# Issuing attention scores and another tile's maxima scores in turns on four row groups, in a gated attention and expert block

## The chip, the cores and the metric

The kernel runs on one core of a Trainium2 chip. The metric is the device time of one execution in microseconds. The engines are TensorE (PE; its weight loads are PEld), VectorE (DVE), ScalarE (ACT), GpSimd (POOL) and SyncE (SP, which issues the transfers). Each works through its own queue in order and waits on semaphores for the others.

## The reference, cut to what matters

```
x = x + tanh(g_xattn) * attention(layernorm(x), ctx)     # 8 tiles of 128 x 128, 16 heads of 8
x = x + tanh(g_ffn)   * experts(layernorm(x))

attention: q = x Wq + bq; k, v = ctx Wkv + bkv
           softmax(q k^T / sqrt(8)) v, heads joined, then Wout and bout
experts:   gates = softmax(x Wg); the two largest, normalised, weigh 8 experts
           each: h = x W1[e] + b1[e]; a, b = halves of h; (a * sigmoid(b)) Wo + bo
```

## The kernel before

There are T = 8 tiles of 128 rows. After a front part (loads, first norm, projections) a loop over slots i = 0 to 7 is written out by hand for every engine. In slot i tile i is scored, tile i-1 is weighted with its values, and tiles i-2 and i-3 go through the output projection, the second norm and the router. FIRST_PAIR_SLOT is 5: from then on each slot also does two pairs of experts, and a loop over the remaining pairs follows. In earlier slots keep_busy (L1074 to L1076) puts filler matmuls of 512 columns on TensorE, whose results nobody reads; FILL says how many.

The scores of a tile are made twice. max_scores(t, half) (L924) makes them with queries on the partitions, for the row maxima that VectorE takes (maxima, L673, its reduction at L680). The maxima are turned on TensorE (maxima_turned), copied by ScalarE and brought by a transfer into a row of q_stack, so that scores(t, half) (L951), which has the keys on the partitions, comes out with the maximum subtracted; ScalarE then takes the exp (L474). q_stack and k_stack hold 4 groups of 32 partitions, HG = 4 head slots in each. A half tile uses two of the four groups: for each g the loop issues one product per group b, of 32 rows by 128 columns:

```
for g in range(HG):
    for b in range(2):
        r = slice(GP * (2 * half + b), GP * (2 * half + b + 1))
        last = mm(ps[:, SCB + b, P * g:P * (g + 1)], k_stack[r, g, t, :], q_stack[r, g, t, :],
                  start=True, stop=True)
```

So half 0 works on row groups 0 and 1 and half 1 on 2 and 3. Scores write PSUM banks 2 and 3 (SCB), max_scores of tiles from 2 on write banks 0 and 1 (MXB). scores(t, half) waits for the exp before it (act_probs), and for half 0 for the maxima row (row_loaded). max_scores(t, half) waits for the maximum before it (dve_maxima), since both use the same banks, and for the first tile of a batch (tiles 0, 2 and 4) for the transfers that stack its keys and queries.

The rest of a slot, by the names that the prediction uses: weighted (L978) multiplies the probabilities by the values; values_turned and attended (VectorE) normalise the heads; attended_turned (L995) turns the result and attended_out (ScalarE, L499) copies it; attention_out (L999) is the output projection; residual (VectorE, L700 to L704) adds it to x and takes the statistics; second_norm is GpSimd's (L379, L386), second_norm_turned TensorE's; x_high and x_low split the result, logits and route make the gates. On the side the expert weights are prepared, one or two experts a slot: GpSimd's w1_centred (L353), ScalarE's w1_high (L517), GpSimd's w1_low (L358). On GpSimd second_norm stands ahead of w1_centred in a slot; on ScalarE w1_high stands last in a slot, ahead of the next exp.

Of the kernel before, what the change touches and what calls it, by code (L numbers as in the profile page):

```python
# [5 lines left out]
def flamingo_gated_block(nc, x, cT, pack1, wqkv, pack2, w1t, w1s, out):  # L6
# [21 lines left out]
    with es:  # L28
# [412 lines left out]
        def _(act):  # L441
# [134 lines left out]
            for i in range(T):  # L576
                exp(i, 0)
                if i == 0:
                    act.wait_ge(pool_v_zeroed, 1)
                    values_in(2)  # L580
                if on(i - 1):
                    values_out(i - 1)
# [9 lines left out]
                if i == FIRST_PAIR_SLOT:  # L592
                    router_exp(0)
                    w1_high(NE - 1)
                    sigmoid(pairs_of(i)[0])
                if on(i - 1):
                    attended_out(i - 1)
                if i > FIRST_PAIR_SLOT:
# [11 lines left out]

            nc.scalar.activation(table[:, :], tanh_g[:, 0:1], ACT.Sigmoid)
            values_out(T - 1)
            for n in range(LATE, T * PAIRS):
# [21 lines left out]
        def _(dve):  # L635
# [189 lines left out]

            for i in range(T):
                if on(i - 2):
                    residual(i - 2)
                if i == T - 1:
                    route(1, range(0, 2))  # L830
                if on(i + 2):
                    maxima(i + 2, 1)
                if i == FIRST_PAIR_SLOT:
# [5 lines left out]
                if i > FIRST_PAIR_SLOT:  # L839
                    if pairs_of(i)[0] % PAIRS == 0:  # L840
                        experts_sum(pairs_of(i)[0] // PAIRS - 1)
                    gated(pairs_of(i)[0])
                if on(i - 1):
                    attended(i - 1)
                if on(i - 3):
                    x_low(i - 3)
                if i == FIRST_PAIR_SLOT:
                    route(0, range(2, ROUTE_STAGES))
                    gated(pairs_of(i)[0])
                if i == T - 1:  # L850
                    route(1, range(2, ROUTE_STAGES))
                if on(i + 3):
                    maxima(i + 3, 0)
                if pairs_of(i):
# [24 lines left out]
        def _(pe):  # L879
# [43 lines left out]

            def max_scores(t, half):  # L924
                n = 2 * t + half
                if half == 0:
                    for b in range(3):
                        if t == BATCH[b][0]:
                            pe.wait_ge(k_stacked[b], 48)
                            pe.wait_ge(q_stacked[b], 48)  # L930
                if n == 1:
                    pe.wait_ge(act_v, 2)
                elif n >= 2:
                    pe.wait_ge(dve_maxima, n - 1 if n < 5 else n)
                o = max_bank(t, half)
                for g in range(HG):
                    for b in range(2):
                        r = slice(GP * (2 * half + b), GP * (2 * half + b + 1))
                        last = mm(ps[:, o + b, P * g:P * (g + 1)], q_stack[r, g, t, :], k_stack[r, g, t, :],  # L939
                                  start=True, stop=True)  # L940
                last.then_inc(pe_max_scores, 1)

# [7 lines left out]

            def scores(t, half):  # L951
                n = 2 * t + half
                if n >= 1:
                    pe.wait_ge(act_probs, n)
                else:
                    pe.wait_ge(dve_maxima, 4)
                if half == 0:
                    pe.wait_ge(row_loaded[t % 2], 16 * (t // 2 + 1))
                for g in range(HG):
                    for b in range(2):  # L960
                        r = slice(GP * (2 * half + b), GP * (2 * half + b + 1))
                        last = mm(ps[:, SCB + b, P * g:P * (g + 1)], k_stack[r, g, t, :], q_stack[r, g, t, :],  # L962
                                  start=True, stop=True)
                last.then_inc(pe_scores, 1)

# [137 lines left out]

            for i in range(T):
                scores(i, 0)
                if on(i - 2):
                    attention_out(i - 2)
                if i == FIRST_PAIR_SLOT:
                    max_scores(i + 2, 1)
                if on(i - 1):  # L1110
                    weighted(i - 1, 0)
                    weighted(i - 1, 1)
                if i == 0:
                    values(2)
                    pe.wait_ge(act_out_weights, 2)
                    mm(ps[:, ATB, 0:D], bvl[:, :], wout_t[:, :], start=True, stop=True).then_inc(pe_value_bias, 1)
                if on(i + 2) and i < FIRST_PAIR_SLOT:
                    max_scores(i + 2, 1)
                if i > FIRST_PAIR_SLOT:
                    experts(pairs_of(i)[0])  # L1120
                elif i < FIRST_PAIR_SLOT:
                    if i == 0:
                        pe.wait_ge(act_v, 3)
                    keep_busy(FILL[i][0], KB[2])
                scores(i, 1)
                if on(i - 1):
# [19 lines left out]

            attention_out(T - 2)
            weighted(T - 1, 0)
            weighted(T - 1, 1)
            for n in range(LATE, T * PAIRS):  # L1150
                experts(n)
# [77 lines left out]
```

## Time and profile before

| | before |
|---|---|
| runs | median 150.43 us, 147.82 to 150.48 (3 runs) |
| the profiled execution | 147.64 us, its span 145.9 us |
| TensorE matmul | 132.4 us busy, 91% of the span |
| VectorE | 88.5 us, 61% |
| GpSimd | 80.3 us, 55% |
| ScalarE | 68.1 us, 47% |
| the chain that ended last | TensorE 62%, VectorE 14% of the span |

The profile is of one execution; its span is counted from the first to the last instruction. In the rows a line such as L962 is the line of the kernel that issued the instruction; out<-in are tiles. A matmul's end is modelled, so the time that it holds the queue is better read from start to start. Some matmul records are missing from a trace.

### The profile page before, as it was taken

What the parts mean: (1) busy time and instruction counts of PE and PEld (TensorE: products, weight loads), DVE (VectorE), ACT (ScalarE), POOL (GpSimd) and SP (SyncE); (2) the same over time, 40 slices, a digit from 0 to 9 for tenths busy, and PEclk for the clock granted to TensorE, in tenths of its full rate; (3) what the DMA queues carried; (4) which work ended last, traced back from release to release, by engine and by line L of the source; (5) the groups of instructions that cost most, each with busy time, mean ns of one, the idle gap of its engine ahead of it and who ended that gap; (6) DMA issues with size and microseconds to landing.
All of it is one profiled execution on the core that took longest, in us unless ns stands there. A gap on an engine that the chain in (4) does not pass through costs nothing.

```text
span 145.9 us, 2710 instructions
## 1 busy us (share of the span) xinstructions
PE 132.4 (91%) x925; PEld 98.7 (68%) x931; DVE 88.5 (61%) x258; ACT 68.1 (47%) x147; POOL 80.3 (55%) x98
## 2 busy tenths in 40 slices
PE   6987868989989899999999998799998999799992
PEld 2464537576776678678877675678686878588891
DVE  5735992425244353353786466859768989686750
ACT  5557254833634235135366676843442453344431
POOL 8498913392190670810935615395886269758420
PEclk9999999655555555555579999999999999999999
DMA  4996675860800000000000000000000000000000
GB/s 126 350 338 215 195 245 194 292 238 10 272 12 7 4 1 1 0 2 4 0 2 0 4 2 0 0 0 7 0 0 18 18 22 4 16 18 0 20 18 18
DMA packets 6221, 9.76 MB, mean 67 GB/s; under 512 B 704, under 2 KB 3904, under 8 KB 6208
## 3 DMA queue, kind: packets, MB, share of 16 engines
q1 hardware_dynamic: 5920, 9.07, 18.5%
q10 hardware_dynamic: 288, 0.52, 1.3%
q8 instruction: 7, 0.11, 0.3%
q14 instruction: 6, 0.05, 0.1%
HBM read 5.85 MB, written 0.52 MB: 44 GB/s over the span
## 4 chain that ended last, share of the span: by engine, by line
PE 62%; DVE 14%; issue 7%; ACT 4%; POOL 4%; DMA 4%; SPq 2%; DVEq 0%; POOLq 0%; ACTq 0%
PE ps L1076 8%; PE ps L962 8%; PE ps L978 8%; PE ps L939 8%; PE ps L1034 6%; PE ps L1036 6%; PE ps L1035 6%; DVE gl L772 4%; DMA q_stack<-max_row 3%; POOL gacc L393 3%; DVE neg_max L680 2%; PE ps L999 2%; PE ps L990 2%; SPq L283 2%; ACT sig L525 2%
## 5 line engine op out<-in xcount | busy, mean ns | idle before, releaser
L393 POOL TENSOR_TENSOR gacc<-gacc,gl 128x256 f32<-128x256 f32 x38 | 28.8, 759 | 20.1 <-DVE gl L772 16.6
L772 DVE SCALAR_TENSOR_TENSOR gl<-ps,comb,sig 128x256 f32<-128x256 f32 x56 | 24.6, 479 | 10.4 <-ACT sig L533 5.7
L680 DVE TENSOR_REDUCE neg_max<-ps 128x8 f32<-128x1024 f32 x16 | 19.3, 1223 | 17.1 <-PE ps L939 17.1
L1034 PE MATMUL ps<-w_hi,q_hi 128*128 128x512 f32 x64 | 27.9, 436 | 0.0
L533 ACT ACTIVATE sig<-ps 128x512 f32<-128x512 f32 (+1 forms) x27 | 15.7, 583 | 25.0 <-PE ps L1036 22.3
L1036 PE MATMUL ps<-w_hi,q_lo 128*128 128x512 f32 x64 | 25.5, 399 | 0.0
L1035 PE MATMUL ps<-w_lo,q_hi 128*128 128x512 f32 x64 | 25.4, 396 | 0.0
L474 ACT ACTIVATE probs<-ps 128x1024 f32<-128x1024 f32 x16 | 16.3, 1022 | 13.6 <-PE ps L962 13.6
L379 POOL TENSOR_TENSOR rstd<-var,half_pow 128x1 f32<-128x1 f32 x8 | 4.5, 568 | 26.6 <-DVE var L704 26.6
L962 PE MATMUL ps<-q_stack,k_stack 32*128 32x128 f32 x128 | 15.1, 372 | 2.7 <-issue 1.7
L962 PEld LDWEIGHTS ps<-q_stack,k_stack 32*128 32x128 f32 x128 | 12.4, 268 | 7.3 <-issue 5.8
L1076 PE MATMUL ps<-idle 128*128 128x512 bf16 x37 | 14.7, 536 | 1.6 <-DVE idle L795 1.2
L939 PEld LDWEIGHTS ps<-k_stack,q_stack 32*128 32x128 f32 x128 | 11.5, 259 | 5.5 <-issue 4.7
L939 PE MATMUL ps<-k_stack,q_stack 32*128 32x128 f32 x128 | 14.0, 363 | 1.0 <-DMA q_stack<-q_lo 1.0
L1036 PEld LDWEIGHTS ps<-w_hi,q_lo 128*128 128x128 f32 x64 | 12.2, 191 | 2.9
L1034 PEld LDWEIGHTS ps<-w_hi,q_hi 128*128 128x128 f32 x64 | 12.4, 193 | 2.4 <-issue 0.4
L978 PE MATMUL ps<-probs,v_pad 128*32 128x128 f32 x256 | 12.9, 366 | 1.1 <-ACT lg L503 1.1
L1035 PEld LDWEIGHTS ps<-w_lo,q_hi 128*128 128x128 f32 x64 | 12.4, 194 | 1.8
L358 POOL TENSOR_TENSOR w_lo<-w,w_hi 128x512 fp32r<-128x512 f32 x8 | 10.2, 1275 | 5.2 <-ACT w_hi L517 5.2
L353 POOL TENSOR_TENSOR w<-w,w1l 128x512 f32<-128x512 f32 x8 | 10.1, 1269 | 3.4 <-DMA w1l<-in_w1s 3.4
L978 PEld LDWEIGHTS ps<-probs,v_pad 128*32 128x32 f32 x256 | 9.4, 146 | 2.9 <-issue 2.1
L1076 PEld LDWEIGHTS ps<-idle 128*128 128x128 bf16 x43 | 4.4, 117 | 7.5 <-issue 4.3
(116 smaller groups left out, 194.1 us busy)
## 6 DMA issues: line engine op xcount, KB each, us to landing
w<-in_w1t SPq DMA_DIRECT2D x4, 512.0 KB, 4.5
w1l<-in_w1s SPq DMA_DIRECT2D x4, 512.0 KB, 5.3
cts<-in_ctx ACTq DMA_DIRECT2D x2, 256.0 KB, 3.7
k_stack<-k_hi SPq DMA_DIRECT2D x4, 128.0 KB, 2.2
q_stack<-q_hi SPq DMA_DIRECT2D x4, 128.0 KB, 2.1
k_stack<-k_hi SPq DMA_DIRECT2D x2, 256.0 KB, 2.4
q_stack<-q_hi SPq DMA_DIRECT2D x2, 256.0 KB, 2.6
out<-y SPq DMA_DIRECT2D x8, 64.0 KB, 1.5
```

Of the source, the lines that this page charges most:

```text
L393: nc.gpsimd.tensor_tensor(gacc[:, t % 2, :], gacc[:, t % 2, :], gl[:, e - 1, :], ALU.add).then_inc(pool_experts_added, 1)
L474: nc.scalar.activation(probs[:, t % 2, half, :, :], ps[:, SCB:SCB + 2, :], ACT.Exp).then_inc(act_probs, 1)
L533: nc.scalar.activation(sig[:, n % 3, e[0]:e[1], :], ps[:, b + e[0]:b + e[1], HH:H2], ACT.Sigmoid).then_inc(act_sigmoids, 1)
L680: nc.vector.tensor_reduce(neg_max[:, t % 2, 8 * half:8 * half + 8].rearrange("p (b g) -> p b g", b=2), ps[:, b:b + 2, :].rearrange("p b (g ...
L772: nc.vector.scalar_tensor_tensor(dst, ps[:, pair_bank(n) + e % 2, 0:HH], comb[:, t, e:e + 1], sig[:, n % 3, e % 2, :], ALU.mult, ALU.mult) ...
L939: last = mm(ps[:, o + b, P * g:P * (g + 1)], q_stack[r, g, t, :], k_stack[r, g, t, :], start=True, stop=True)
L962: last = mm(ps[:, SCB + b, P * g:P * (g + 1)], k_stack[r, g, t, :], q_stack[r, g, t, :], start=True, stop=True)
L978: last = mm(ps[GP * r:GP * (r + 1), PVB, P * gp:P * (gp + 1)], v_slot(t, half, HG * gp + r), probs[:, t % 2, half, gp, P * r:P * (r + 1)], ...
L1034: mm(o, x_hi[:, t, :], w_hi[:, e, :], start=True, stop=False)
L1035: mm(o, x_hi[:, t, :], w_lo[:, e, :], start=False, stop=False)
L1036: last = mm(o, x_lo[:, t, :], w_hi[:, e, :], start=False, stop=True)
L1076: mm(ps[:, bank, :], idle[:, 0:P], idle[:, :], start=True, stop=True)
```

## The change

Two pairs of functions are split into a wait and the products of one g. scores(t, half, next_t) waits for its own conditions and for those of max_scores(next_t, 1 - half), and then issues for each g two products of scores and two of max_scores. Slot i calls scores(i, 0, i + 2) and scores(i, 1, i + 3); the separate calls of max_scores in the loop are gone, those of the front part stay. attended_turned(i-1), at the end of slot i, becomes attended_turned(i-2) behind the first scores of the next slot, and attention_out(i-2) goes behind weighted. On VectorE the two maxima move ahead of residual and of attended, and in slots 3 to 5 attended goes behind x_low. On ScalarE attended_out moves to the next slot, behind its first exp.

```diff
@@ ScalarE, slot i @@
+                if on(i - 2):
+                    attended_out(i - 2)
                 if on(i - 1):
                     values_out(i - 1)
...
-                if on(i - 1):
-                    attended_out(i - 1)
@@ VectorE, slot i @@
+                if on(i + 2):
+                    maxima(i + 2, 1)
                 if on(i - 2):
                     residual(i - 2)
...
-                if on(i + 2):
-                    maxima(i + 2, 1)
...
-                if on(i - 1):
-                    attended(i - 1)
+                if on(i + 3):
+                    maxima(i + 3, 0)
+                if i > FIRST_PAIR_SLOT or i < 3:
+                    if on(i - 1):
+                        attended(i - 1)
                 if on(i - 3):
                     x_low(i - 3)
+                if 3 <= i <= FIRST_PAIR_SLOT:
+                    attended(i - 1)
...
-                if on(i + 3):
-                    maxima(i + 3, 0)
@@ TensorE @@
+            def scores(t, half, next_t):
+
+                scores_ready(t, half)
+                if on(next_t):
+                    max_scores_ready(next_t, 1 - half)
                 for g in range(HG):
...
+                    score_products(t, half, g)
+                    if on(next_t):
+                        max_products(next_t, 1 - half, g)
...
-                scores(i, 0)
+                scores(i, 0, i + 2)
                 if on(i - 2):
-                    attention_out(i - 2)
-                if i == FIRST_PAIR_SLOT:
-                    max_scores(i + 2, 1)
+                    attended_turned(i - 2)
                 if on(i - 1):
                     weighted(i - 1, 0)
                     weighted(i - 1, 1)
+                if on(i - 2):
+                    attention_out(i - 2)
...
-                if on(i + 2) and i < FIRST_PAIR_SLOT:
-                    max_scores(i + 2, 1)
...
-                scores(i, 1)
+                scores(i, 1, i + 3)
...
-                if on(i + 3):
-                    max_scores(i + 3, 0)
...
-                if on(i - 1):
-                    attended_turned(i - 1)
```

TensorE in slot 2 before, from the last of its first scores to its second scores and the maxima scores behind them (L962 scores, L999 attention_out, L978 weighted, L939 max_scores, L1076 filler, L990 values_turned, L949 maxima_turned):

```order
L962 MATMUL ps<-q_stack,k_stack 128x128 x7
L999 MATMUL ps<-wout_t,attT 128x128 [waits act_attended]
L978 MATMUL ps<-probs,v_pad 32x128 [waits act_values,act_probs]
L978 MATMUL ps<-probs,v_pad 32x128 x7
L978 MATMUL ps<-probs,v_pad 32x128 [waits act_probs]
L978 MATMUL ps<-probs,v_pad 32x128 x7
L939 MATMUL ps<-k_stack,q_stack 128x128 [waits dve_maxima]
L939 MATMUL ps<-k_stack,q_stack 128x128 x7
L1076 MATMUL ps<-idle 128x512
L962 MATMUL ps<-q_stack,k_stack 128x128 [waits act_probs]
```

The same place of the change, from the last turn of the first scores (its lines: L974 scores, L944 max_scores, L1018 attended_turned, L1001 weighted, L1022 attention_out, L1099 filler):

```order
L974 MATMUL ps<-q_stack,k_stack 128x128 x2
L944 MATMUL ps<-k_stack,q_stack 128x128 x2
L1018 MATMUL ps<-pk,att 128x128 [waits dve_attended]
L1001 MATMUL ps<-probs,v_pad 32x128 [waits act_values,act_probs]
L1001 MATMUL ps<-probs,v_pad 32x128 x7
L1001 MATMUL ps<-probs,v_pad 32x128 [waits act_probs]
L1001 MATMUL ps<-probs,v_pad 32x128 x7
L1022 MATMUL ps<-wout_t,attT 128x128 [waits act_attended]
L1099 MATMUL ps<-idle 128x512
L974 MATMUL ps<-q_stack,k_stack 128x128 [waits dve_maxima,act_probs]
L974 MATMUL ps<-q_stack,k_stack 128x128
L944 MATMUL ps<-k_stack,q_stack 128x128 x2
```

The separate block of eight max_scores products is gone, two of them stand behind every two scores products, the scores wait for dve_maxima too, and attention_out has changed sides with weighted.

VectorE in slot 2 before (L700 to L704 residual, L680 maxima, L691 and L692 attended):

```order
L700 TENSOR_TENSOR xs<-ps,xs 128x128 [waits pool_residual,pe_attention_out]
L702 BN_STATS stats<-xs 128x6 [waits dve_x1]
L703 BN_AGGR mv<-stats 128x2 [waits dve_chain]
L704 TENSOR_SCALAR var<-mv 128x1 [waits dve_chain]
L680 TENSOR_REDUCE neg_max<-ps 128x8 [waits pe_max_scores]
L691 RECIPROCAL rden<-ps 128x16 [waits pe_values_turned]
L692 TENSOR_TENSOR att<-ps,rden 128x128 [waits dve_chain]
L680 TENSOR_REDUCE neg_max<-ps 128x8 [waits pe_maxima_turned,pe_max_scores]
```

VectorE in slot 2 of the change (each line one higher):

```order
L681 TENSOR_REDUCE neg_max<-ps 128x8 [waits pe_max_scores]
L701 TENSOR_TENSOR xs<-ps,xs 128x128 [waits pool_residual,pe_attention_out]
L703 BN_STATS stats<-xs 128x6 [waits dve_x1]
L704 BN_AGGR mv<-stats 128x2 [waits dve_chain]
L705 TENSOR_SCALAR var<-mv 128x1 [waits dve_chain]
L681 TENSOR_REDUCE neg_max<-ps 128x8 [waits pe_maxima_turned,pe_max_scores]
L692 RECIPROCAL rden<-ps 128x16 [waits pe_values_turned]
L693 TENSOR_TENSOR att<-ps,rden 128x128 [waits dve_chain]
```

The first maximum has moved from behind the residual to ahead of it, the second from behind attended to ahead of it.

## Rows read from the trace of the kernel before

**Rows 1.** The page's clock granted to TensorE, 40 slices of the span, in tenths

```profile
PEclk9999999655555555555579999999999999999999
```

**Rows 2.** Busy time by stretch: length, engines (instructions), PEclk, DMA share, GB/s

```profile
24.00:28.00 4.00, 3.34 (x30) 1.96 (x29) 2.71 (x3) 2.92 (x7) 0.14 (x1) 0.85 0.97 367
...
72.00:76.00 4.00, 4.00 (x17) 3.39 (x17) 3.24 (x14) 2.66 (x7) 2.33 (x2) 0.68 0.01 2
```

**Rows 3.** Timeline of TensorE in slot 2: start, length, line, tiles, shape, count

```profile
36.45 1.11 PE L962 MATMUL ps<-q_stack,k_stack 32*128 32x128 f32 x8
37.49 0.80 PE L999 MATMUL ps<-wout_t,attT 128*128 128x128 f32 x2
38.22 1.94 PE L978 MATMUL ps<-probs,v_pad 128*32 128x128 f32 x32
40.08 1.11 PE L939 MATMUL ps<-k_stack,q_stack 32*128 32x128 f32 x8
41.66 1.11 PE L962 MATMUL ps<-q_stack,k_stack 32*128 32x128 f32 x8 [0.47 <-issue]
...
43.54 1.11 PE L939 MATMUL ps<-k_stack,q_stack 32*128 32x128 f32 x8
44.58 1.03 PE L1076 MATMUL ps<-idle 128*128 128x512 bf16 x2
45.41 0.42 PE L995 MATMUL ps<-pk,att 128*128 128x128 f32 x1
45.76 1.11 PE L962 MATMUL ps<-q_stack,k_stack 32*128 32x128 f32 x8
```

**Rows 4.** The same timeline in slots 0 and 1, 3, and where 4, 5 and experts begin

```profile
24.71 0.66 PE L962 MATMUL ps<-q_stack,k_stack 32*128 32x128 f32 x8 [0.28 <-issue]
...
27.86 1.12 PE L962 MATMUL ps<-q_stack,k_stack 32*128 32x128 f32 x8
...
54.93 0.42 PE L995 MATMUL ps<-pk,att 128*128 128x128 f32 x1
55.00 0.35 PE L1013 MATMUL ps<-wg_hi,q_hi 128*128 128x8 f32 x1
...
55.71 1.11 PE L962 MATMUL ps<-q_stack,k_stack 32*128 32x128 f32 x8
...
66.09 1.11 PE L962 MATMUL ps<-q_stack,k_stack 32*128 32x128 f32 x8
...
72.57 0.78 PE L1034 MATMUL ps<-w_hi,q_hi 128*128 128x512 f32 x1
```

**Rows 5.** The timeline's first row of slot 2, cut at 36.80 and at 37.00 us

```profile
36.45 0.69 PE L962 MATMUL ps<-q_stack,k_stack 32*128 32x128 f32 x4
...
36.45 0.90 PE L962 MATMUL ps<-q_stack,k_stack 32*128 32x128 f32 x6
```

**Rows 6.** Timeline of VectorE: a maximum, and first and last of a residual

```profile
26.72 1.23 DVE L680 TENSOR_REDUCE neg_max<-ps 128x8 f32<-128x1024 f32 x1 [0.76 <-PE ps L939]
...
47.63 0.29 DVE L700 TENSOR_TENSOR xs<-ps,xs 128x128 f32<-128x128 f32 x1 [1.71 <-PE ps L999]
...
48.50 0.15 DVE L704 TENSOR_SCALAR var<-mv 128x1 f32<-128x1 f32 x1
```

**Rows 7.** Timeline of ScalarE and GpSimd in slot 3

```profile
46.03 0.62 ACT L517 CAST w_hi<-w 128x512 fp32r<-128x512 f32 x1
46.91 1.02 ACT L474 ACTIVATE probs<-ps 128x1024 f32<-128x1024 f32 x1 [0.27 <-PE ps L962]
48.73 0.58 POOL L379 TENSOR_TENSOR rstd<-var,half_pow 128x1 f32<-128x1 f32 x1 [5.31 <-DVE var L704]
...
50.23 1.27 POOL L353 TENSOR_TENSOR w<-w,w1l 128x512 f32<-128x512 f32 x1
```

**Rows 8.** The last stacking transfer of tiles 4 to 7: issue; time to landing

```profile
25.67 0.61 SPq L283 DMA_DIRECT2D q_stack<-q_lo  x1
...
q_stack<-q_lo SPq DMA_DIRECT2D x1, 256.0 KB, 2.6
```

More of the change, by code:

```diff
@@ L611, in _ @@
             nc.scalar.activation(table[:, :], tanh_g[:, 0:1], ACT.Sigmoid)
+            attended_out(T - 2)
             values_out(T - 1)
@@ L922, in queries, with max_scores_ready @@
                    stop=True).then_inc(pe_q_projected, 1)
-            def max_scores(t, half):
+            def max_scores_ready(t, half):
                 n = 2 * t + half
@@ L934, in max_scores, with max_products @@
                     pe.wait_ge(dve_maxima, n - 1 if n < 5 else n)
+            def max_products(t, half, g):
                 o = max_bank(t, half)
-                for g in range(HG):
[L937 to L941, printed above, removed]
+                for b in range(2):
+                    r = slice(GP * (2 * half + b), GP * (2 * half + b + 1))
+                    last = mm(ps[:, o + b, P * g:P * (g + 1)], q_stack[r, g, t, :], k_stack[r, g, t, :],
+                              start=True, stop=True)
+                if g == HG - 1:
+                    last.then_inc(pe_max_scores, 1)
+            def max_scores(t, half):
+                max_scores_ready(t, half)
+                for g in range(HG):
+                    max_products(t, half, g)
             def maxima_turned(t):
@@ L949, in maxima_turned, with scores_ready @@
                 nc.tensor.transpose(ps[:, TMB, 0:P], neg_max[:, t % 2, :], ident).then_inc(pe_maxima_turned, 1)
-            def scores(t, half):
+            def scores_ready(t, half):
                 n = 2 * t + half
@@ L958, in scores, with score_products @@
                     pe.wait_ge(row_loaded[t % 2], 16 * (t // 2 + 1))
-                for g in range(HG):
[L960 to L964, printed above, removed]
+            def score_products(t, half, g):
+                for b in range(2):
+                    r = slice(GP * (2 * half + b), GP * (2 * half + b + 1))
+                    last = mm(ps[:, SCB + b, P * g:P * (g + 1)], k_stack[r, g, t, :], q_stack[r, g, t, :],
+                              start=True, stop=True)
+                if g == HG - 1:
+                    last.then_inc(pe_scores, 1)
+            def scores(t, half, next_t):
+                scores_ready(t, half)
+                if on(next_t):
+                    max_scores_ready(next_t, 1 - half)
+                for g in range(HG):
+                    score_products(t, half, g)
+                    if on(next_t):
+                        max_products(next_t, 1 - half, g)
             def weighted(t, half):
@@ L1145, in _ @@
                     experts(pairs_of(i)[1])
-            attention_out(T - 2)
+            attended_turned(T - 2)
             weighted(T - 1, 0)
             weighted(T - 1, 1)
+            attention_out(T - 2)
             for n in range(LATE, T * PAIRS):
```

## The prediction, made before the result was known

> **What bounds the kernel now.** I read the clock line of the page first [rows 1]: the digits are tenths of full speed, and TensorE has its full clock until about 26 us and again from about 75 us; between them it is granted 1.2 GHz. The table by stretches puts numbers on it [rows 2]: 0.85 on average in 24 to 28 us, 0.68 in 72 to 76 us. The two levels are 2.4 GHz (1.0) and 1.2 GHz (0.5). A mean of 0.85 is 1.2 us of the four at the lower one, so the clock fell at about 26.8 us; 0.68 is 2.56 us of the four, so it came back at about 74.6.
>
> Then the timeline of TensorE in slot 2 [rows 3]. Its rows stand start to start without a hole: scores 1.04 us, attention_out 0.73, weighted 1.86, maxima scores 1.04, one filler and then scores again, the two small turns, maxima scores again from 43.54 to 44.58 (1.04), two fillers 0.83, the attended turn 0.35. The slot is 9.31 us from 36.45 to 45.76. The 0.54 us ahead of 41.66 hold the one filler of the program whose record is missing. So in the slow-clock stretch TensorE's own queue is the bound: VectorE and ScalarE wait for it (a maximum needs 1.23 us, an exp 1.02 [rows 6, 7]). Slots 3 and 4 are the same with second_norm and logits added: 9.95 and 10.38 us [rows 3, 4]. The expert matmuls begin at 72.57 [rows 4], and what follows hangs on them.
>
> **How a batch of scores is made up.** One batch is 8 products on two row groups. The row cut at 36.80 holds 4 products and the row cut at 37.00 holds 6, with ends 0.21 us apart [rows 5]: each turn of the loop over g starts two products together, 0.21 us after the last two. Four turns are 0.84 us; the batch holds the queue for 1.04, the rest being the tail. Two row groups lie idle all that time. Whether four row groups run as two do is shown by no row. The nearest is weighted [rows 3]: 32 instructions of a quarter of the columns each in 1.94 us. At 0.21 us a turn, four at a time make 8 turns and 1.7 us plus a tail; two at a time would be 3.4 us. So the array does run four partial products at a time, there by columns.
>
> **The change, part by part.**
>
> *Fused batches.* Eleven max_scores batches move into a score batch: scores(0,0) to scores(5,0), each with the other two row groups. Cost of a fused batch: from below 1.04 us (four turns of 0.21 with four products each, two banks of maxima beside two of scores); from above 2.08, the two batches one after the other. I take 1.04, because weighted is the nearest row. TensorE: Matmul & The Clock Gate of the Trainium skill ("Measured speedup vs the span model") gives 3.07 times, not 4, for four row groups; the estimate by it is a turn of 0.28 us, 0.28 us more a batch of four turns, and a time of about 140.2. No row here shows four row groups, so none can agree or disagree.
>
> *Nine of the eleven at the slow clock.* From scores(1,0) to scores(5,0) the slots lose nine batches of 1.04: 9.36 us.
>
> *Slot 0.* At the fast clock the end of the slot isn't dense. Before, maxima(2,1) came late and scores(1,0) started at 27.86 [rows 4]. After, I leave scores(0,1) at 24.71: the filler in front of it waits, by the code, for ScalarE's copy of the last values, which the change does not move. With it go the products of maxima(3,0): 0.66 for the batch, 1.23 for the maximum, 0.05 on each hand-over [rows 4, 6], so scores(1,0) starts at 26.70. That is 1.16 us.
>
> *New waits of the scores.* Each fused batch now waits for the maximum before it as well as for the exp, and everything on TensorE queues behind. First half: the fused batch is 1.11 long, the maximum is done 1.11 + 0.05 + 1.23 + 0.05 = 2.44 us after its start; TensorE gets there after 1.04 + 0.35 + 1.86 + 0.73 + 0.54 = 4.52. Hidden. Second half: 1.88 (41.66 to 43.54) + 0.83 = 2.71 against 2.44: hidden with 0.27 us left. The exp is ready at 1.15 + 1.02 + 0.05 = 2.22 [rows 3, 7]. The maxima stand ahead of residual and attended on VectorE now, as this needs. If the cover goes, the price is the shortfall, twice a slot.
>
> *The first batch of tiles 4 to 7* used to be awaited at 34.23 and now at scores(1,1): 26.70 + 1.04 + 1.86 + 0.54 = 30.1. Its last transfer is issued at 25.67 with 2.6 us to landing [rows 8], so about 28.9 with its issue time. Hidden; SP's order is untouched.
>
> *Attended turn and attention_out.* The turn moves behind the next first scores, attention_out behind weighted. The count of TensorE's work is unchanged, but in slots 3 and 4 the turn cost only 0.07 where logits followed it (54.93 to 55.00 [rows 4]) and 0.35 in slot 2. I charge 0.28 twice: 0.56 lost. The residual starts after 1.04 + 0.35 + 1.86 + 0.80 = 4.05 us of the slot instead of 1.9. Behind it hang: 1.02 on VectorE (47.63 to 48.65), 1.50 on GpSimd (48.73 to 50.23), w1_centred 1.27, and ScalarE's w1_high 0.62, ahead of the next exp [rows 6, 7]. With the hand-overs that ends at 8.6, where the next exp could start at 7.23 + 1.15 = 8.38 in slot 2: 0.2 late, but the scores that need this exp come 4.5 us after their predecessor. Hidden, with over 2 us left.
>
> *After slot 5* nothing is fused, the experts pace TensorE, and the moved turn and attention_out change places with neighbours of the same length. I cost that at nothing; the cover is the experts' matmuls, which go on while VectorE handles the residual.
>
> **The sum.** 1.16 + 9.36 - 0.56 = 9.96 us less than the profiled execution's own 147.64 (span 145.9 and 1.7 around it): **137.7 us**. The runs' median, 150.43, is 2.8 above that execution and the lowest run is 147.82; the new kernel may sit as much higher, so this case alone holds 136.5 to 140.5.
>
> **The rivals.**
>
> *The clock stays up, or returns early (about 130).* In the stretch where the clock fell TensorE was busy for only 3.34 of 4 us [rows 2]; before the rise it ran 512-wide expert products. After the change slot 0 runs three fillers about a microsecond earlier in front of the fall, and the slow slots are denser. TensorE: Matmul & The Clock Gate of the Trainium skill ("Part 1: The HAM clock gate (the "warmup" mystery)") says that activity releases the throttle; the trace agrees at 74.6 us, during experts. At the full clock a batch is 0.66 instead of 1.11 [rows 3, 4], and TensorE would not bound the slots. The ring would: exp 1.02, attention_out 0.80, residual 1.02, second norm 1.50, w1_centred 1.27, w1_high 0.62, next exp: 6.23, with the attended copy between them some 6.5 (my estimate). Slots 2 to 4 at 6.5 instead of 7.23, 8.15 and 8.58 save 4.5. Slot 1 and the front of slot 5 save about 1.4 each, bounded by exp and maximum. The experts' first 2.0 us, now at half clock, save 1.0. Some 8 us: 129.5 to 130; a clock that changes inside the stretch gives anything between. Against it: with its queue as dense as in [rows 3], TensorE did not get its clock back until the experts. Chance 0.35.
>
> *The four row groups don't run together (147 to 148).* Then the change does not do what it says: fused batches cost 2.08, the nine batches are back, slot 0 keeps at most its 1.16 and the turn costs 0.56. For it: no row with four row groups. Against it: weighted. Chance 0.10.
>
> *The turns drain into each other (about 160).* If each pair of maxima products waits for the pair of scores products to end, because the two write different banks, a batch is 8 pairs of 0.41 [rows 5], 3.3 us instead of 2.08: 1.2 lost on each of eleven, 13 us. It decides from 0.52 us a turn of four (2.08 / 4) against 0.21. Against it: pairs on two banks already start together 0.21 apart. Chance 0.05.
>
> **How the numbers follow.** The forecast has 0.50. With the early clock at 0.35, both signs of the rest are small. The range goes from 129.5 (full early clock) to 141 (the high runs of the forecast, with half a microsecond for hand-overs that I rounded away), and leaves out the two rivals above it. Within 2% (3 us), about what a measurement here can tell from no change, lies only the third case: faster 0.85, same 0.10, slower 0.05.
>
> **What would show it.** Right: 16 products a fused batch in about 1.1 us at the low clock; slot 2 about 7.2, slots 3 and 4 about 8.2 and 8.6; the first expert matmul near 62.5 (72.57 - 9.96); TensorE without holes over 0.3 us from slot 1 to 5; granted clock low from about 27 until about 2 us after the first expert. Wrong: a fused batch near 2 us (third case) or over it (fourth); exps that wait for w1_high and slots near 6.5 with a granted clock of 1.0 in 28 to 60 us (second case). A stall of the first scores of a slot behind a maximum would show that the 0.27 us was not there.

## The result and the profile after

| | before | after |
|---|---|---|
| times, us | median 149.12, 146.58 to 150.48 (4 runs) | median 133.81, 132.62 to 134.83 (4 runs) |
| ratio, 95% interval | | 0.906 [0.890, 0.922], faster |
| the profiled execution, its span | 147.64, 145.9 | 134.83, 133.0 |
| mean granted clock of that execution | 0.836 | 0.923 |

The granted clock is not the same in every execution of one and the same kernel, and on the chips of the later runs the kernel before mostly kept its full clock; so below every time has its mean granted clock beside it.

The page of the kernel after, its clock line and the chain that ended last:

```profile
PEclk9999999999655557999869999999999999999999
...
PE 40%; POOL 16%; issue 13%; DVE 13%; ACT 9%; DMA 5%; SPq 2%; DVEq 0%; POOLq 0%; ACTq 0%
```

Against [rows 1] the row of fives has shrunk from twelve slices to four, and a second short dip stands at the 20th and 21st slice. TensorE's share of the chain went from 62% to 40%, and GpSimd, with 4% before, now holds 16%. The table by stretches of the kernel after (the columns as in [rows 2]) dates the clock:

```profile
32.00:36.00 4.00, 2.50 (x50) 1.78 (x48) 1.71 (x3) 1.97 (x4) 2.10 (x2) 0.81 0.69 218
...
48.00:52.00 4.00, 3.78 (x51) 2.59 (x52) 1.81 (x5) 1.17 (x3) 1.29 (x2) 0.55 0.00 0
...
64.00:68.00 4.00, 3.24 (x10) 2.20 (x12) 2.59 (x9) 1.06 (x4) 2.62 (x4) 0.65 0.02 4
68.00:72.00 4.00, 3.90 (x29) 3.11 (x29) 1.53 (x5) 3.36 (x7) 2.37 (x4) 0.92 0.01 2
```

Read as the prediction read 24 to 28 us: 0.81 is 1.5 us of the four at 1.2 GHz, so the clock fell at about 34.5 us; 0.55 puts its return at about 51.6; 0.65 and 0.92 put the second dip at 65.2 to 68.6. That is 20.5 us at the low clock, against 47.8 before (26.8 to 74.6).

The fused batch itself, in TensorE's timeline of the kernel after, slot 3 at the low clock. L974 is scores, L944 max_scores, L1018 the attended turn behind them:

```profile
38.54 0.47 PE L974 MATMUL ps<-q_stack,k_stack 32*128 32x128 f32 x2
38.54 0.47 PE L944 MATMUL ps<-k_stack,q_stack 32*128 32x128 f32 x2
38.81 0.41 PE L974 MATMUL ps<-q_stack,k_stack 32*128 32x128 f32 x2
...
39.24 0.41 PE L944 MATMUL ps<-k_stack,q_stack 32*128 32x128 f32 x2
39.59 0.47 PE L1018 MATMUL ps<-pk,att 128*128 128x128 f32 x1
```

Two products of each kind start together, and from the second turn (38.81) to the fourth (39.24, its scores beside it) a turn takes 0.21 us, as it did with two in all in [rows 5]; 16 products hold the queue from 38.54 to 39.59, 1.05 us, where 8 held it for 1.04 in [rows 3]. The slots, start to start of their first scores, with the forecast made of the prediction's own steps:

| us | before | forecast | after |
|---|---|---|---|
| up to slot 0 | 21.87 | 21.87 | 22.06 |
| slot 0 | 5.99 | 4.83 | 4.96 |
| slot 1 | 8.59 | 6.51 | 4.56 |
| slot 2 | 9.31 | 7.23 | 6.96 |
| slot 3 | 9.95 | 8.15 | 7.93 |
| slot 4 | 10.38 | 8.58 | 7.67 |
| slot 5 | 10.82 | 9.78 | 6.81 |
| slot 6 | 7.05 | 7.05 | 10.31 |
| from slot 7 on | 61.90 | 61.90 | 61.80 |

Slots 1 and 5 are 1.95 and 2.97 us under the forecast: they ran at the full clock, slot 1 before it fell and slot 5 after it came back (the first expert product starts at 57.66 us, not 72.57). Slot 6 gives 3.26 back.

Slot 2 shows a new wait. TensorE there, at the full clock up to 34.5 (L1022 is attention_out):

```profile
31.58 0.33 PE L974 MATMUL ps<-q_stack,k_stack 32*128 32x128 f32 x2 [0.54 <-DVE neg_max L681]
...
32.17 0.33 PE L1018 MATMUL ps<-pk,att 128*128 128x128 f32 x1
...
34.66 0.79 PE L1022 MATMUL ps<-wout_t,attT 128*128 128x128 f32 x2 [1.14 <-ACT attT L499]
35.80 0.47 PE L974 MATMUL ps<-q_stack,k_stack 32*128 32x128 f32 x2 [0.36 <-issue]
```

A fused batch takes 0.59 us here (31.58 to 32.17). It had waited 0.54 for a maximum; attention_out waited 1.14 for the attended copy. ScalarE says why the copy was late:

```profile
32.90 0.62 ACT L517 CAST w_hi<-w 128x512 fp32r<-128x512 f32 x1 [1.06 <-POOL w L353]
33.43 1.02 ACT L474 ACTIVATE probs<-ps 128x1024 f32<-128x1024 f32 x1
34.34 0.26 ACT L499 COPY attT<-ps 128x128 f32<-128x128 f32 x1
...
39.38 0.62 ACT L517 CAST w_hi<-w 128x512 fp32r<-128x512 f32 x1 [1.26 <-POOL w L353]
39.91 1.02 ACT L474 ACTIVATE probs<-ps 128x1024 f32<-128x1024 f32 x1
```

w1_high (L517) waits for GpSimd's w1_centred (L353), and the exp and the attended copy queue behind it. GpSimd's own timeline has w1_centred behind its add of the output bias (L418) in slot 2, and behind second_norm (its L386) in slot 3:

```profile
29.28 2.36 POOL L418 TENSOR_TENSOR xs<-xs,bout_t 128x1024 f32<-128x1024 f32 x1
31.59 1.28 POOL L353 TENSOR_TENSOR w<-w,w1l 128x512 f32<-128x512 f32 x1
...
37.27 0.84 POOL L386 TENSOR_SCALAR xn<-xs,mv,rstd 128x127 f32<-128x127 f32 x1
38.08 1.27 POOL L353 TENSOR_TENSOR w<-w,w1l 128x512 f32<-128x512 f32 x1
```

In slot 6 it is the same, on TensorE:

```profile
60.39 0.39 PE L1058 MATMUL ps<-w_lo,q_hi 128*128 128x512 f32 x1
60.62 0.40 PE L1059 MATMUL ps<-w_hi,q_lo 128*128 128x512 f32 x1
60.94 0.66 PE L974 MATMUL ps<-q_stack,k_stack 32*128 32x128 f32 x8
...
62.63 1.08 PE L1001 MATMUL ps<-probs,v_pad 128*32 128x128 f32 x32 [0.76 <-ACT lg L503]
64.76 0.49 PE L1022 MATMUL ps<-wout_t,attT 128*128 128x128 f32 x2 [1.05 <-ACT attT L499]
...
65.55 0.63 PE L1058 MATMUL ps<-w_lo,q_hi 128*128 128x512 f32 x1
65.97 0.63 PE L1059 MATMUL ps<-w_hi,q_lo 128*128 128x512 f32 x1
```

and on ScalarE:

```profile
60.65 0.62 ACT L517 CAST w_hi<-w 128x512 fp32r<-128x512 f32 x1 [1.86 <-POOL w L353]
```

w1_high waits 1.86 us for w1_centred, and the sigmoids, the copy of the logits (L503) and the exp stand behind it, up to the attended copy at 64.45. After these waits the clock falls once more, and an expert product costs 0.42 us (65.55 to 65.97) instead of 0.23 (60.39 to 60.62).

### The profile page after: what moved, and what is told of

It reads as the page before. It is cut to its first block, busy times and chain, and to the rows that moved or that the text cites. A ratio compares the mean times of both kernels' runs of the same rounds, so it can differ in the third digit from the quotient of the medians.

```text
span 133.0 us, 2715 instructions
## 1 busy us (share of the span) xinstructions
PE 115.0 (86%) x925; PEld 84.2 (63%) x931; DVE 89.0 (67%) x258; ACT 67.2 (51%) x147; POOL 80.2 (60%) x98
## 4 chain that ended last, share of the span: by engine, by line
PE 40%; POOL 16%; issue 13%; DVE 13%; ACT 9%; DMA 5%; SPq 2%; DVEq 0%; POOLq 0%; ACTq 0%
PE ps L1057 6%; PE ps L1059 6%; PE ps L1058 6%; PE ps L1099 6%; POOL w L353 4%; DVE gl L773 3%; PE ps L974 3%; POOL gacc L393 3%; DMA q_stack<-max_row 3%; POOL w_lo L358 3%; PE ps L1022 3%; SPq L283 2%; PE ps L1001 2%; POOL xn L386 2%; DVE neg_max L681 2%
## 5 line engine op out<-in xcount | busy, mean ns | idle before, releaser
L974 PE MATMUL ps<-q_stack,k_stack 32*128 32x128 f32 x128 | 12.8, 327 | 4.2 <-DVE neg_max L681 1.1
L974 PEld LDWEIGHTS ps<-q_stack,k_stack 32*128 32x128 f32 x128 | 10.5, 228 | 8.7 <-issue 3.7
L1099 PE MATMUL ps<-idle 128*128 128x512 bf16 x37 | 13.8, 510 | 1.4 <-DVE idle L796 1.2
L944 PE MATMUL ps<-k_stack,q_stack 32*128 32x128 f32 x128 | 11.8, 320 | 1.0 <-DMA q_stack<-q_lo 1.0
L353 POOL TENSOR_TENSOR w<-w,w1l 128x512 f32<-128x512 f32 x8 | 10.1, 1271 | 3.1 <-DMA w1l<-in_w1s 3.1
L1001 PE MATMUL ps<-probs,v_pad 128*32 128x128 f32 x256 | 10.4, 312 | 1.0 <-ACT lg L503 0.9
L944 PEld LDWEIGHTS ps<-k_stack,q_stack 32*128 32x128 f32 x128 | 9.6, 220 | 2.2 <-issue 1.7
L1099 PEld LDWEIGHTS ps<-idle 128*128 128x128 bf16 x43 | 5.4, 126 | 7.8 <-issue 4.9
L1001 PEld LDWEIGHTS ps<-probs,v_pad 128*32 128x32 f32 x256 | 7.7, 124 | 2.5 <-issue 2.0
```

The costliest lines, as they stand in the source:

```text
L1001: last = mm(ps[GP * r:GP * (r + 1), PVB, P * gp:P * (gp + 1)], v_slot(t, half, HG * gp + r), probs[:, t % 2, half, gp, P * r:P * (r + 1)], ...
L1099: mm(ps[:, bank, :], idle[:, 0:P], idle[:, :], start=True, stop=True)
```

## The experiments

After the result two things had to be told apart. One reading: the turns made the batches cheap, the clock is low for less time, and a ring closed by the late attention_out (residual, second_norm, w1_centred, w1_high, exp, attended copy, attention_out) now bounds the full-clock slots. The others: what helps is issue order or the moved steps and not the row groups; or the gain is the clock alone. The ratios here are to those executions of the kernel before, on the same chip, that kept their clock; that kernel took 127.1 to 129.7 us at a clock of 0.973 to 1.0 (18 of 27 executions on these chips), 138.7 and 143.6 at 0.900 and 0.868, and 146.8 to 150.4 at 0.805 to 0.837.

**e1_blocks: the same waits, but first all eight products of scores, then all eight of max_scores.**

```diff
                 for g in range(HG):
                     score_products(t, half, g)
-                    if on(next_t):
-                        max_products(next_t, 1 - half, g)
+                if on(next_t):
+                    for g in range(HG):
+                        max_products(next_t, 1 - half, g)
```

> The changed kernel, but in a fused batch all eight products of scores come first and the eight of max_scores after them, instead of in turns of two and two; waits, order of everything else and counts are the same. Theory (the turns keep four row groups at work and halve the price of two batches): a fused batch holds TensorE for about 2.1 us at the low clock and 1.2 at the full one instead of 1.05 and 0.6, nine to eleven of them give back 6 to 11 us, so 140 to 147 us. Rival (the gain lies in the new order of waits and in the clock, and the row groups matter little): within 2 us of the changed kernel, 132 to 136.

Measured: 132.86 us (median of 4; 132.39 to 132.95 at 0.948 to 0.961, and 137.14 at 0.91), ratio 1.029 [1.021, 1.038]. TensorE's timeline, at the low clock:

```profile
47.94 0.47 PE L974 MATMUL ps<-q_stack,k_stack 32*128 32x128 f32 x2
47.96 0.47 PE L944 MATMUL ps<-k_stack,q_stack 32*128 32x128 f32 x2
48.21 0.41 PE L974 MATMUL ps<-q_stack,k_stack 32*128 32x128 f32 x2
...
49.01 0.69 PE L1014 MATMUL ps<-pk,o_sb 128*128 128x128 f32 x2
```

The max products, which the kernel issues last, start beside the first scores products all the same, and the batch takes 1.07 us (47.94 to 49.01). The trace has no record of the order of issue, and a matmul's end is modelled; but both results are there, since the exp of these scores starts at 49.09 and VectorE's maximum at 49.18:

```profile
49.18 1.23 DVE L681 TENSOR_REDUCE neg_max<-ps 128x8 f32<-128x1024 f32 x1 [0.97 <-PE ps L944]
```

So the run did not do what it was made for: products on idle row groups start ahead of earlier ones whose row groups are busy, and issue in turns is not what lets the four groups run together. That they are in one batch, with nothing between, is enough. That an engine works through its own queue in order, as the first section has it, does not hold for the starts of these products. TensorE: Matmul & The Clock Gate of the Trainium skill ("Part 3: Packing small matmuls — row/col tiling") says that matmuls start and end strictly in program order; by the starts above (47.96 ahead of 48.21) they do not start so.

**e2_turns_only and e3_moves_only: the two halves of the change.** e2 keeps the fused batches and puts the attended turn, its copy, attention_out and VectorE's attended back in their old places; e3 is the kernel before with only TensorE's and ScalarE's of these moved.

```diff
 e2, TensorE (from the kernel after)
-                    attended_turned(i - 2)
+                    attention_out(i - 2)
                 if on(i - 1):
                     weighted(i - 1, 0)
                     weighted(i - 1, 1)
-                if on(i - 2):
-                    attention_out(i - 2)
...
+                if on(i - 1):
+                    attended_turned(i - 1)
 e3, TensorE (from the kernel before): the same lines the other way round
```

> The changed kernel with the attended turn, the attended copy and attention_out back in their places of before; the fused turns stay. Theory (the turns carry the gain): 132 to 138 us; the attended turn at the end of a slot now stands behind a maximum on VectorE and may stall TensorE by 0.3 to 0.6 us a slot. Rival (the moves carry the gain): 143 us or more.

> The kernel before with only the moves: the attended turn and its copy behind the next first scores and attention_out behind weighted; max_scores stays apart. Theory (turns): TensorE does the work of before, so 146 to 151 us, within 2% of before. Rival (moves): below 143 us.

Measured: e2 127.48 us (126.76 and 126.95 at 1.0, 128.00 at 0.973, 130.90 at 0.96), ratio 0.987 [0.977, 0.997]. e3 147.32 (141.16 and 141.59 at 0.89, 153.04 and 153.33 at 0.797), ratio 1.097 [1.084, 1.109]. At nearly the same clock the kernel before took 138.72 at 0.900 and 150.44 at 0.805, 2.4 to 2.9 us less; part of that is the clock, since the kernel before itself went from 138.72 to 143.58 between 0.900 and 0.868, so an estimate for the moves alone is a loss of 1 to 2 us. The gain is thus not that of the moves but of the fused batches, and it has two sizes. With the clock full it is small in this order: e2 took 126.76 and 126.95 where the kernel before took 127.14 at 1.0, and 128.00 where that took 129.33 to 129.67 at 0.973. The large one, some 15 us in the first result, needs a kernel before whose clock is down. (e3 moved attention_out without the fused batches' order on VectorE, so its loss need not be exactly theirs in the kernel after.)

**f1_after: the kernel after once more, beside a kernel before that keeps its clock.** No edit.

> The changed kernel itself, in the same rounds as the kernel before. Theory (its gain is the price of nine batches at the low clock; at the full clock TensorE is not the bound, and a ring of second norm, weight preparation, exp and attended copy is): 130 to 135 us, while executions of the kernel before with a mean granted clock over 0.97 take 128 to 130 and those under 0.85 take 146 to 151. Rival (the turns carry a gain at either clock): below 128 us wherever its own clock is over 0.95.

Measured: 132.36 us (131.95 to 133.79 at 0.935 to 0.961, 6 runs), ratio 1.035 [1.026, 1.044]. Against a kernel before that keeps its clock the change is a loss of 3.5%. Its own time hardly varies: 131.95 to 134.83 in its ten executions. Slot 3 of this run shows the ring. ScalarE:

```profile
38.52 0.62 ACT L517 CAST w_hi<-w 128x512 fp32r<-128x512 f32 x1 [1.93 <-POOL w L353]
39.05 1.02 ACT L474 ACTIVATE probs<-ps 128x1024 f32<-128x1024 f32 x1
39.96 0.26 ACT L499 COPY attT<-ps 128x128 f32<-128x128 f32 x1
```

GpSimd:

```profile
36.41 0.84 POOL L386 TENSOR_SCALAR xn<-xs,mv,rstd 128x127 f32<-128x127 f32 x1
37.22 1.27 POOL L353 TENSOR_TENSOR w<-w,w1l 128x512 f32<-128x512 f32 x1
```

TensorE:

```profile
34.09 0.49 PE L1022 MATMUL ps<-wout_t,attT 128*128 128x128 f32 x2 [1.13 <-ACT attT L499]
...
40.27 0.49 PE L1022 MATMUL ps<-wout_t,attT 128*128 128x128 f32 x2 [1.39 <-ACT attT L499]
```

From one attention_out to the next, 34.09 to 40.27, the ring takes 6.18 us: the norm ends at 37.25, w1_centred at 38.49, w1_high is behind it, the exp behind that, and TensorE waits 1.39. The slot is 7.01 us, the first 5.2 of them at the full clock, as the table by stretches of f1_after says (0.77: the clock fell at about 42.2):

```profile
36.00:40.00 4.00, 2.25 (x51) 1.51 (x49) 2.47 (x4) 2.07 (x5) 3.61 (x4) 1.00 0.12 48
40.00:44.00 4.00, 3.27 (x31) 2.19 (x32) 2.72 (x8) 1.81 (x6) 2.00 (x3) 0.77 0.02 4
```

**e4_before_fill: the kernel before, more filler in slot 0 (4 and 6 matmuls for 1 and 3).**

```diff
-0: (1, 3),
+0: (4, 6),
```

> The kernel before with more fillers in slot 0 alone, 4 and 6 instead of 1 and 3, at the place where its granted clock fell. Theory on the clock (it fell because slot 0 leaves TensorE too little to do, and the change filled that place): the clock stays up past 30 us, for one slot at least, and the time falls to 138 to 145 us without any fused batch. Rival (the clock falls whatever slot 0 does, and in the changed kernel it stayed up for another reason): clock down by 30.5 us, 147 to 152 us.

Measured: 128.67 to 129.25 at 0.987 three times and 144.30 at 0.868, ratio 1.000 [0.991, 1.008]. That is what the kernel before did on that chip without the filler, low executions included, so it says nothing on what makes the clock fall at 26.8 us. Its trace gives what the old order takes at the full clock: slots 1 to 4 of 5.08, 5.50, 5.73 and 5.84 us, under the 7.01 of the changed kernel's slot 3.

**e5_weights_first: the kernel after, GpSimd's w1_centred ahead of second_norm.**

```diff
-                if on(i - 2):
-                    second_norm(i - 2)
                 if 0 <= i < NE - 2:
                     w1_centred(i + 2)
+                if on(i - 2):
+                    second_norm(i - 2)
```

> The changed kernel with one swap on GpSimd: in each slot w1_centred goes ahead of second_norm, so that ScalarE's w1_high, which stands ahead of the next exp, no longer waits for the residual. Theory (the ring bounds the slots at the full clock): slots 2 to 4 take 4.6 to 5.3 us at the full clock instead of 6.5 to 7, ScalarE no longer waits for GpSimd ahead of an exp, 125 to 129 us. Rival (something else, the maxima or TensorE, holds the slots): slots over 6 us, 130 to 135.

Measured: 126.39 us (126.03 to 126.46 at 0.986 to 1.0 five times, 133.67 at 0.922), ratio 0.985 [0.979, 0.991]. In ScalarE's timeline w1_high no longer waits, and the exp waits only for its scores:

```profile
36.58 0.61 ACT L517 CAST w_hi<-w 128x512 fp32r<-128x512 f32 x1
37.72 1.02 ACT L474 ACTIVATE probs<-ps 128x1024 f32<-128x1024 f32 x1 [0.53 <-PE ps L974]
```

and in the table by stretches TensorE is busy for 3.22 us of these four, where f1_after had 2.25:

```profile
36.00:40.00 4.00, 3.22 (x69) 2.24 (x68) 3.04 (x6) 2.74 (x6) 3.70 (x4) 1.00 0.08 29
```

Slots 3, 4 and 6 are 5.31, 5.47 and 8.08 us, for 7.01, 7.63 and 10.41 in f1_after. Swapping two steps of one engine takes 6.0 us off (132.36 to 126.39) and, in five of six executions, nearly all the time at the low clock. So the ring bounded the kernel after, and with the ring's waits go the falls of its clock that came behind them; how the 6.0 us divide into waits and clock no run separates. Slot 2 is not the ring's: it takes 5.94 us here and 5.92 in f1_after.

**e9_turns_weights_first and e6_before_weights_first: the same swap in e2 and in the kernel before.**

> Fused turns, the attended turn and attention_out in their old places, and w1_centred ahead of second_norm on GpSimd. Theory (the ring is already short here because attention_out goes first; the attended turn's wait of about 0.9 us at the end of each slot stays): 125 to 127.5 us, 0 to 1 under the same kernel without the swap. Rival (the ring bounds this order too): 124 or less.

> The kernel before with only w1_centred ahead of second_norm on GpSimd. Theory (in the kernel before attention_out goes ahead of weighted, the residual is early and no exp waits for the weights; at the full clock TensorE itself holds the slots at 5.1 to 5.8 us): within 1% of the kernel before at the same clock, 127 to 130 us where the clock is up. Rival (the swap alone carries what it gave the changed kernel): 125 to 126.5.

Measured: e9 128.55 us (127.22 to 129.26 at 0.96 to 0.986, 137.17 at 0.874), ratio 0.995 [0.985, 1.005]; e6 128.50 and 129.19 with the clock up, 146.53 and 147.87 with it down, ratio 1.003 [0.994, 1.012]. Where attention_out stands early the swap brings nothing that can be seen in the whole time. Beside e5 at the same clock of 0.986 (126.45) e9 took 127.22 and 127.52: with the ring open the moved steps are a small gain, 0.7 to 1.1 us, rather than a loss.

**e10_weights_first_fill: e5 with more filler, ahead of slot 0 and in slots 1 to 4.**

```diff
-"front": 2, "lead": 2, 0: (1, 3), 1: (1, 2), 2: (1, 2), 3: (1, 2), 4: (2, 2)
+"front": 3, "lead": 5, 0: (1, 3), 1: (1, 4), 2: (1, 4), 3: (1, 4), 4: (2, 4)
```

> The changed kernel with the swap on GpSimd and more fillers where TensorE waits: front 3, lead 5, second halves of slots 1 to 4 with 4. Theory (what TensorE does in its waits decides whether the clock stays up): mean granted clock 0.97 or more in most executions, a spread under 3 us, 124 to 128 us. Rival (fillers in these places do not hold the clock): as many executions with a low clock as without them, and 1 to 3 us more than without wherever the clock is low.

Measured: 125.87 us (125.20 to 127.59 at 0.985 to 1.0, 6 runs), ratio 0.979 [0.971, 0.988]. It is the fastest of all, 125.20 to 126.30 where its clock was 1.0 (the kernel before: 127.14). That the filler holds the clock is not shown: no execution in six was under 0.985, against one in six of e5 (0.922).

**e12_apart: e10 with each max_scores batch on its own, behind the attended or the values turn.**

```diff
-                scores(i, 0, i + 2)
+                scores(i, 0, -1)
                 if on(i - 2):
                     attended_turned(i - 2)
+                if on(i + 2):
+                    max_scores(i + 2, 1)
...
-                scores(i, 1, i + 3)
+                scores(i, 1, -1)
                 if on(i - 1):
                     values_turned(i - 1)
+                if on(i + 3):
+                    max_scores(i + 3, 0)
```

> The kernel with the swap on GpSimd and the added fillers (125.9 us), but with each max_scores batch behind the attended turn or the values turn instead of in turns with the scores; from the second half of slot 1 on no two batches touch, the waits stay almost where they are. Theory (two batches on four row groups run in the time of one): each of eight batches holds TensorE 0.6 us longer at the full clock and its maximum starts 0.6 to 0.9 later, which the loop from maximum to maximum feels: slots 2 to 4 longer by 0.6 to 1.5 us each, 128 to 131 us. Rival (with the clock up TensorE's time is not what holds a slot): within 1 us, 125 to 127.

Measured: 130.69 us (130.57 to 130.69 at 1.0, 132.83 and 132.90 at 0.974), ratio 1.017 [1.010, 1.024]. Two batches apart are 0.59 us each, as this piece of TensorE's timeline shows (39.11 to 39.70 for the second):

```profile
38.09 0.66 PE L974 MATMUL ps<-q_stack,k_stack 32*128 32x128 f32 x8
...
39.11 0.66 PE L944 MATMUL ps<-k_stack,q_stack 32*128 32x128 f32 x8
39.70 1.08 PE L1001 MATMUL ps<-probs,v_pad 128*32 128x128 f32 x32
```

The first three of the eleven pairs have no product between them and still run side by side (they start at 22.07 and 22.10 in slot 0), although issued one after the other, as in e1. So eight are apart, and eight of 0.59 are 4.7 us. Measured are 4.8 (130.69 less 125.87; the two ratios are 0.038 apart). In the two profiled executions, 5.1 us apart, 4.0 of it lie in slots 0 to 6 (slots 3 and 4 longer by 1.52 and 1.40) and 1.1 ahead of slot 0, where the two kernels do not differ. So with the ring open and the clock full, fusing is worth some 4 us in this order. It is not what fusing adds to the kernel before: e12 at 1.0 is 3.4 us slower than that kernel at 1.0 (127.14).

**g1_after_cold and g2_before_cold: the kernels after and before without the filler ahead of slot 1, to have both at the low clock.**

```diff
-"start": 16, "stacking": 6, "front": 2, "lead": 2, 0: (1, 3),
+"start": 0, "stacking": 0, "front": 0, "lead": 0, 0: (0, 0),
```

> The kernel before without any filler ahead of slot 1, so that the clock should be down when slot 1 begins. Theory (down, it stays down until the experts run, whatever the slots do): mean clock 0.80 to 0.85, slots 1 to 4 of 8.6, 9.3, 10.0 and 10.4 us as in the profile of before, 145 to 152 us in nearly all executions. Rival (the fillers left in slots 1 to 4 bring it back): mean clock over 0.92, under 138 us.

> The changed kernel without any filler ahead of slot 1. Theory (at the low clock the turns save nine batches of 1.04 us, and the denser slots bring the clock back before the experts): low slots of 6.2, 7.2, 8.2 and 8.6 us, clock back inside slots 1 to 5, 132 to 140 us, at least 9 us under the kernel before without these fillers. Rival (the turns do nothing for the clock): mean clock 0.80 to 0.85 and 137 to 142 us; second rival (the change saves nothing at the low clock): 145 or more.

Measured: g2 150.49 us (149.14 to 152.32 at 0.773 to 0.792, 5 runs), g1 135.62 (134.04 to 139.36 at 0.838 to 0.922, 5 runs): 14.9 us apart. The clock line of g2, then that of g1:

```profile
PEclk9997555555555555555559999999999999999999
```

```profile
PEclk9999655555899999999779999999999999999999
```

Both lose their clock at 13 to 14 us. Before gets it back with the experts only, after in slot 1; there the table by stretches of g1 has

```profile
30.00:34.00 4.00, 2.98 (x48) 2.45 (x49) 1.64 (x2) 3.33 (x8) 2.41 (x2) 0.50 0.79 250
34.00:38.00 4.00, 3.45 (x66) 2.71 (x70) 2.51 (x4) 2.98 (x5) 3.64 (x3) 0.91 0.42 163
```

Ahead of the rise TensorE had run fused batches and weighted, with a wait of 1.05 us for a maximum between. Over all executions with the fillers ahead of slot 1 in place: of the kernels with fused batches 36 executions reached 137.2 us at most; of those without (before, e3, e4, e6, e12) 20 of 48 took 138.7 us or more. From the same low start g1 gets its clock back early and g2 only with the experts. Low up to about the experts were also the profiled executions of before, e3 and e6 (this one came back at about 63.7 us, before its first expert at 70.18). But fused batches are not the only thing that keeps or restores the clock: e12's five executions, batches apart and filler added, were all at 0.974 or above, and the profiled e4 had its clock down at about 18.5 us (0.81 from 16 to 20) and back at 21.8 (0.77 from 20 to 24) without a fused batch. Why is open: g1 and g2 differ in row groups at work and also in the moved steps and the order on VectorE.

Nor is the gain the clock alone. At the same mean clock of 0.84, which is all that the record has of these executions, the fused g1 took 139.36 us, without its filler, and the kernel before 146.77 to 147.99; at 0.87 the fused e9 took 137.17 and the kernel before 143.58. At the low clock the fused kernels are thus some 6 to 8 us faster, near the 9.36 that the prediction put on nine batches.

## Why the prediction was right, and where it was not

The time, 133.81 us, lies in the range of 129.5 to 141 and the sign is right, but it is 3.9 under the forecast of 137.7 and below that case's own range (136.5 to 140.5). It stands between the likeliest case and the first rival, as that rival's "a clock that changes inside the stretch gives anything between" has it: the range was right because it held both cases, and within it the number owes something to luck, since the time gained by the clock in slots 1, 4 and 5 (5.83 us) and lost in slot 6 (3.26) were both outside the sum.

**Right: the batch.** "I take 1.04": measured 1.05 at the low clock and 0.59 at the full one. With it the two rivals in which the groups don't run together, or drain into each other, fall. TensorE: Matmul & The Clock Gate of the Trainium skill ("Measured speedup vs the span model") has 3.07 times for four row groups (measured with 512 columns), by which an estimate of the turn was 0.28; the trace does not agree, the turn stayed 0.21 for these products of 128 columns. The 1.04 was taken from weighted, which works by columns; that row groups run so too no row of before had shown.

**Right: slot 0 and the transfers.** 1.16 us were forecast for slot 0, 1.03 came. Slot 1 at 4.56 us leaves no room for a late stack transfer.

**Right where the clock was low: slots 2 and 3, and the slacks.** 6.96 for 7.23 and 7.93 for 8.15. The second half's 0.27 us held: at 38.54 the scores start with no wait. At the full clock it did not: at 31.58 the scores wait 0.54 for a maximum. The exp of slot 3 was forecast 0.2 late; it starts at 39.91, and 38.54 + 1.15 is 39.69.

**Wrong: "nine of the eleven at the slow clock".** The clock is the step that failed. It stayed up to 34.5 us instead of 26.8 and returned at 51.6 instead of with the experts, so slots 1 and 5 and the second half of slot 4 were not those of the sum: 1.95, 2.97 and 0.91 us more gained. The argument against the rival, that a queue as dense as in [rows 3] did not get its clock back, was read from a kernel with two row groups at work at a time; nothing in it said that it holds for four, and in the profiled execution of e6 that queue, too, got its clock back before the experts (63.7 us). And the kernel before was itself at either clock: all four of its executions beside the first result took over 146 us, 18 of 27 later ones under 130.

**Wrong as soon as the clock is up: "hidden, with over 2 us left".** Those 2 us were TensorE's time at 1.2 GHz. At 2.4 GHz the same lag makes attention_out wait for the attended copy, and the ring closes: 6.18 us by f1_after, for the 6.5 of the rival. e5 opens it and gains 6 us. Slot 2's wait is another that the sum did not name, GpSimd's add of the output bias (2.36 us from 29.28), which stands ahead of w1_centred and is left as it was by e5 (5.94 us).

**Wrong: "after slot 5 ... at nothing".** Slot 6 is 3.26 us longer. The expert products were to cover the residual; but w1_high stands ahead of the sigmoids and the exp on ScalarE there too, so the attended copy and attention_out come late, and TensorE waits 0.76 and 1.05 and then loses its clock. e5 brings slot 6 to 8.08, so 2.2 us of the 3.3 are the ring and the clock dip behind it. Of the last 1.0, half goes when attention_out, which waits 0.56 for its copy in e5, stands in its old place: slot 6 is 7.56 us in e9. The other half, from 7.05 to 7.56, stays open; in e9 TensorE waits 0.43 there for VectorE's gated product (L772).

**The sum of it.** From the forecast to the execution measured: slot 0 and its start +0.32, slots 1 to 5 -1.95, -0.27, -0.22, -0.91 and -2.97, slot 6 +3.26, the rest -0.10: -2.84, which is 137.7 less 134.83 within rounding.

**What stays open.** What decides whether a given execution of the kernel before falls to 1.2 GHz at 26.8 us: e4 does not tell, and chips differ. And what brings the clock back early in the kernels with fused batches: e10 and e12 differ in the batches alone, but both kept their clock, and no run varied the row groups from a low clock with everything else held.

## What to carry to other kernels

Small products that use part of the row groups are worth putting into one batch with others on the idle groups: sixteen cost the time of eight, and what stands between them (here a matmul on the whole array), not their order, is what keeps them apart. When a step is moved later because the queue in front of it is slow, work out its slack at both clocks, since a slack of two microseconds at 1.2 GHz was a wait of 1.4 at 2.4; and look on each side engine for a step that does not need the late result but stands behind one that does (here w1_centred behind second_norm). Compare at a known granted clock: the kernel before was 11% slower than the changed one where its clock fell, and 3.4% faster where it stayed up.

## What the hardware showed that was not expected

One kernel, the one before, took 127.14 us at a mean clock of 1.0 and 150.44 at 0.805, on two chips; on one chip, beside f1_after, it took 127.14 at 1.0 and 147.69 at 0.836. No record shows what differed.

In these rows VectorE's small operations of the router end with GpSimd's instruction beside them. VectorE at the end of slot 5 of the kernel after, then GpSimd:

```profile
59.35 1.29 DVE L734 CAST idxf<-idx 128x4 f32<-128x4 uint32 x1
...
60.74 1.23 DVE L738 TENSOR_TENSOR eq<-pk,idxf 128x16 f32<-128x16 f32 x2
```

```profile
59.33 1.29 POOL L353 TENSOR_TENSOR w<-w,w1l 128x512 f32<-128x512 f32 x1
60.58 2.53 POOL L358 TENSOR_TENSOR w_lo<-w,w_hi 128x512 fp32r<-128x512 f32 x2
```

A cast of four elements a partition takes 1.29 us, where the same cast takes 0.16 in the kernel before, and the two comparisons behind it 1.23; they end at 60.64 and 61.97, where the first addition of GpSimd ends at 60.62 and the second, half of the two in its row, at some 61.85. SBUF — State Buffer of the Trainium skill ("Who interferes with whom") has VectorE and GpSimd share a pair of ports that one instruction holds to its end, and the rows agree. By these two rows the router is some 2 us late. That it set the time here is not shown; e5, 6.0 us faster, has the same cast at 1.31 us.
